# Zero rows under a score contraction, and three value parts summed in PSUM: windowed attention with an expert gate

## The chip, the core and the metric

The kernel runs on one core of a Trainium2 chip. Its time is the device time of one execution in microseconds. TensorE (PE) multiplies and writes to PSUM, VectorE (DVE), ScalarE (ACT) and GpSimd (POOL) work element by element, and SyncE (SP) only issues transfers here. The profile shows TensorE's weight loads as an engine of their own, PEld.

## What is computed

For each of 8 sequences of 512 tokens with 128 features, in float32: a layer norm, attention with 16 heads of 8 features over the last 64 tokens, a layer of 16 experts (4 chosen a token) with a shared expert, and the product of the two added to the input.

```
xn = layernorm(x)
q, k, v = heads of xn @ Wq.T, xn @ Wk.T, xn @ Wv.T
scores = q . k[the last 64 positions] / sqrt(8)
s = (softmax(scores) @ v) as rows @ Wo.T
g = silu(experts(xn, chosen 4 of 16) + shared(xn))
x = x + s * g
```

## The kernel before

**Two parts.** The first part (up to about 270 us) makes q, k and v and the experts' output g for all 8 sequences, in 72 chunks of 128 hidden features (9 a sequence), in split arithmetic: each operand is a high and a low part, and a product is three matmuls (L961 to L963). q and k are also split, into three bfloat16 parts each. They go through scratch memory in HBM (parts_out) and come back as stacks: 6 products of parts x 8 features make 48 rows, so that one bfloat16 matmul with a contraction over 48 partitions gives a score of nearly full precision. The stacks k_stack and q_stack stand in two buffers each, unit 0 and 1, of half a sequence (4 blocks). k_stack 1 shares its memory ("shared" in the profile) with activations of the last two sequences, and both q_stacks share theirs with the router's intermediate values. The values v are three bfloat16 parts too, which stand side by side with a column of ones: 25 columns a head, in v_tok and then v_win.

**The attention part** takes 64 steps, one block of 64 queries each, 8 a sequence. The first 8 steps and the last 6 are written out, and a hardware loop of 8 steps runs between them. Each engine has its own instruction stream, in the order in which the code writes it; semaphores alone tie them together. In step j TensorE does:
- scores(j): for each of two halves of the heads a mask matmul (512 columns, L1102) that opens a bank of PSUM, and 8 score matmuls (L1104). A half waits (prob_ok) for the exponential that read the same bank two steps earlier.
- values(j-3): for 8 pairs of heads the product of probabilities and v_win, once with the high part of the probabilities (p_hi, L1136) and once with the low part (p_lo, L1137), both into 50 columns of ps_pv.
- shift(j-1): 32 matmuls (L1118) that take each row's maximum off the scores.
- an output projection (L1147) or a transpose back (L1151), the transpose of the normalised rows of step j-4 (L1142), and the transpose of the maxima (L1111).

ScalarE takes the exponential of each half (L632), copies transposed rows (L649) and makes p_hi (L639); GpSimd makes p_lo (half_block, L506). VectorE takes the two halves' row maxima (row_max, L870), the reciprocal of the denominators (L894), the sum of the three value parts (value_sum, L898), minus the maximum (L877, L883, L887), the normalisation (L905) and the gate or the residual (L913, L918).

**Names on other engines.** SyncE's load_stack fills the first 48 rows of a stack's buffer. The loads for unit 1 of the first sequence wait for up_ok, which says that TensorE is through with the shared memory. GpSimd's low_part (L473) makes the low part of each chunk's hidden values in the first part, and pass2_constants puts the attention's constants between those.

Of the kernel before, what the change touches and what calls it, by code (L numbers as in the profile page):

```python
# [17 lines left out]
P = 128  # L18
# [16 lines left out]
BLK = WINDOW  # L35
# [6 lines left out]
PARTS = 3  # L42
VC = PARTS * HD + 1
UNIT = SEQ // 2
UNIT_BLOCKS = UNIT // BLK

# [18 lines left out]
def build(nc, x, wq, wk, wv, wo, gate_k, gate_b, w_gate, w_up, w_down, sw_gate, sw_up, sw_down, out):  # L65
# [8 lines left out]
    with ctx:  # L74
# [6 lines left out]
        def wait(eng, s, v):  # L81
# [86 lines left out]
        y_out = work[:, 2 * SEQ:3 * SEQ].rearrange("p (t d) -> p t d", d=D)  # L168
        o_sum = sb("o_sum", [P, HEADS, HD], f32)
        o_rec = sb("o_rec", [P, HEADS], f32)  # L170
# [16 lines left out]
            ("stats_ok", "aggr_ok", "std_ok", "rstd_ok", "xn_ok", "centred_ok"))  # L187
        var_ok, power_ok = sem("var_ok"), sem("power_ok")
        identb_ok, wt_ok, wt_hi_ok, wt_split = (sem(n) for n in ("identb_ok", "wt_ok", "wt_hi_ok", "wt_split"))
# [18 lines left out]
        prob_ok, phi_ok, plo_ok, pv_ok = sem("prob_ok"), sem("phi_ok"), sem("plo_ok"), sem("pv_ok")  # L208
        osum_ok, orec_ok, onorm_ok, ot_ok, otc_ok = (sem(n) for n in ("osum_ok", "orec_ok", "onorm_ok", "ot_ok", "otc_ok"))
        att_ok, z_ok, zt_ok, y_done = (sem(n) for n in  # L210
# [9 lines left out]
        def heads_view(ap):  # L220
            return ap.rearrange("p (t h d) -> p t h d", t=TILES, h=HEADS)

        def loop(eng, body, n):
# [33 lines left out]
        def _(sp):  # L257
# [113 lines left out]
        def _(pool):  # L371
# [16 lines left out]
            then(nc.gpsimd.memset(c_tok[:, :, :].rearrange("p t e -> p (t e)").bitcast(f32), 0.0))  # L388
            nc.gpsimd.memset(v_tok[:, :, :, VC - 1:VC], 1.0).then_inc(const_ok, 1)
            then(nc.gpsimd.memset(power[:, :], -0.5))  # L390
# [52 lines left out]
            def pass2_constants(c):  # L443

                b, f = divmod(c, CHUNKS)
                if b == 2 and f % 2 == 0 and f // 2 < PIECES:
                    rows_of_halves(f // 2)
                if b == 3 and f == 0:
                    window_masks()

            def part3(n, b):
                pool.wait_ge(part2_ok[n], b + 1)
                if n < 2:
                    nc.gpsimd.tensor_tensor(qk_part[n][:, 2, :], rest[n], qk_part[n][:, 1, :], ALU.subtract).then_inc(part3_ok[n], 1)
                else:
                    nc.gpsimd.tensor_tensor(v_tok[:, :, :, 2 * HD:3 * HD], heads_view(rest[2]), v_tok[:, :, :, HD:2 * HD],
                                            ALU.subtract).then_inc(part3_ok[2], 1)
# [34 lines left out]
            for c in range(ALL_CHUNKS):  # L492
# [6 lines left out]
                pass2_constants(c)  # L499
            low_part(ALL_CHUNKS - 1, ALL_CHUNKS - 1)  # L500


# [12 lines left out]
        def _(act):  # L515
# [22 lines left out]
            def part1(n, b, src):  # L538
                act.wait_ge(proj_ok[n], b + 1)
                wait(act, scr_out[n], 16 * b * WRITES[n])  # L540
                if n < 2:
                    nc.scalar.activation(qk_part[n][:, 0, :], src[:, :], ACT.Copy,
                                         scale=HD ** -0.5 if n == 0 else 1.0).then_inc(part1_ok[n], 1)
                else:
                    nc.scalar.copy(v_tok[:, :, :, 0:HD], heads_view(src[:, :])).then_inc(part1_ok[n], 1)

            def part2(n, b):
                act.wait_ge(rest_ok[n], b + 1)
                if n < 2:
                    nc.scalar.copy(qk_part[n][:, 1, :], rest[n]).then_inc(part2_ok[n], 1)  # L550
                else:
                    nc.scalar.copy(v_tok[:, :, :, HD:2 * HD], heads_view(rest[2])).then_inc(part2_ok[n], 1)

# [109 lines left out]
        def _(dve):  # L663
# [141 lines left out]
            def part_rest(n, b, src):  # L805
# [5 lines left out]
                elif n == 1:  # L811
                    nc.vector.tensor_tensor(rest[n], src[:, :], qk_part[n][:, 0, :], ALU.subtract).then_inc(rest_ok[n], 1)
                else:
                    nc.vector.tensor_tensor(heads_view(rest[n]), heads_view(src[:, :]), v_tok[:, :, :, 0:HD], ALU.subtract).then_inc(rest_ok[n], 1)

# [74 lines left out]
            def denominator(j, p):  # L890
                wait(dve, onorm_ok, j)
                dve.wait_ge(pv_ok, HALVES * (j + 1))
                o = ps_pv[p][:, 0:HEADS * VC].rearrange("p (h c) -> p h c", c=VC)
                nc.vector.reciprocal(o_rec[:, :], o[:, :, VC - 1]).then_inc(orec_ok, 1)  # L894

            def value_sum(j, p):
                o = ps_pv[p][:, 0:HEADS * VC].rearrange("p (h c) -> p h c", c=VC)
                nc.vector.tensor_reduce(o_sum[:, :, :], o[:, :, 0:PARTS * HD].rearrange("p h (n d) -> p h d n", n=PARTS),  # L898
                                        AX.X, ALU.add).then_inc(osum_ok, 1)
# [21 lines left out]
            def step(b, k, first=False, tail=False):  # L921
# [34 lines left out]
        def _(pe):  # L956
# [136 lines left out]
            def scores(b, k):  # L1093
# [3 lines left out]
                for h in range(HALVES):  # L1097
# [24 lines left out]
            def values(b, j, m):  # L1122
# [5 lines left out]
                for h in range(HALVES):  # L1128
                    at = (j * HALVES + h) % PBUFS
                    pe.wait_ge(plo_ok, m * HALVES + h + 1)  # L1130
                    for pr in range(PAIRS):
                        pos = h * POS + 2 * pr
                        dst = ps_pv[p][:, pos * VC:(pos + 2) * VC]
                        v = v_win[u][:, j % 2, j % UNIT_BLOCKS // 2, pos * VC:(pos + 2) * VC]
# [77 lines left out]
```

## Time and profile before

| | |
|---|---|
| median of 3 runs | 486.73 us (482.39 to 487.36) |
| profiled execution | 483.52 us, span 481.8 us |
| granted TensorE clock, mean | 0.939 |
| busy: PE, DVE, ACT, POOL | 86%, 77%, 61%, 65% |
| matmuls, weight loads | 5405, 5468 |

The span runs from the first to the last instruction that the profile shows; 1.7 us of the execution's own time lie around it. A busy share is a mean over both parts.

### The profile page before, as it was taken

The numbers are of one execution on the slowest core, as the hardware profiler recorded it, in microseconds if no ns is written. First come the engines' busy times: TensorE is split into PE (matmuls) and PEld (weight loads), VectorE is DVE, ScalarE is ACT, GpSimd is POOL, SyncE is SP. The second block draws the span as 40 slices with busy tenths as digits, with TensorE's granted clock in tenths as the row PEclk, the third lists the DMA queues.
The fourth block names the chain that finished last, engine by engine and source line by source line (L and its number), as shares of the span: only waits on it lengthen the run. The fifth ranks groups of instructions, "written<-read, shape, count | busy, mean of one in ns | idle before, by whom it ended". The sixth has DMA issues, their size and how long they took to land.

```text
span 481.8 us, 15414 instructions
## 1 busy us (share of the span) xinstructions
PE 413.1 (86%) x5405; PEld 322.7 (67%) x5468; DVE 368.9 (77%) x945; ACT 293.5 (61%) x621; POOL 315.1 (65%) x285
## 2 busy tenths in 40 slices
PE   2726697968799999999999889899898989998984
PEld 1614475747477777777777667677777777777773
DVE  6796776587955555565656689799999999999993
ACT  4232323444355565656565578678887878788883
POOL 7852933543599866656565576667777777777773
PEclk9855978997899999999999999899999999999996
DMA  7971000023142424247624646648383838383500
GB/s 181 218 212 35 1 0 3 0 65 95 44 140 65 139 65 139 65 140 146 201 64 140 139 81 118 117 90 147 89 144 81 152 69 154 74 157 73 113 11 24
DMA packets 57313, 48.08 MB, mean 100 GB/s; under 512 B 14401, under 2 KB 53697, under 8 KB 55745
## 3 DMA queue, kind: packets, MB, share of 16 engines
q1 hardware_dynamic: 57280, 47.68, 43.4%
q8 instruction: 17, 0.28, 0.3%
q14 instruction: 16, 0.12, 0.1%
HBM read 24.85 MB, written 22.81 MB: 99 GB/s over the span
## 4 chain that ended last, share of the span: by engine, by line
PE 66%; DVE 6%; issue 5%; POOL 4%; ACT 2%; POOLq 0%; ACTq 0%; DVEq 0%
PE bank L1118 10%; PE bank L1104 10%; PE bank L961 9%; PE bank L962 9%; PE bank L963 9%; PE bank L1102 4%; PE bank L1136 4%; PE bank L1137 3%; PE bank L1052 2%; PE bank L1147 2%; POOL h_lo L473 2%; POOL head_row L425 1%; PE bank L1111 1%; PE bank L1142 1%; ACT sil L632 1%
## 5 line engine op out<-in xcount | busy, mean ns | idle before, releaser
L473 POOL TENSOR_TENSOR h_lo<-hid,h_hi 128x512 fp32r<-128x512 f32 x72 | 93.2, 1297 | 85.8 <-ACT h_hi L604 84.9
L850 DVE TENSOR_TENSOR sil<-sil,bank 128x512 f32<-128x512 f32 x64 | 43.9, 687 | 65.5 <-PE bank L963 52.2
L506 POOL TENSOR_TENSOR work<-sil,work 128x512 f16<-128x512 f32 x64 | 72.9, 1160 | 32.0 <-ACT work L639 32.0
L506 POOL TENSOR_TENSOR work<-hid,work 128x512 f16<-128x512 f32 x64 | 72.8, 1158 | 27.6 <-ACT work L639 27.1
L870 DVE TRANSPOSE_TENSOR_REDUCE mx<-bank 128x16 f32<-128x512 f32 x128 | 84.4, 697 | 6.5 <-PE bank L1104 3.6
L599 ACT ACTIVATE sil<-bank 128x512 f32<-128x512 f32 x72 | 43.1, 599 | 58.0 <-PE bank L963 57.3
L1118 PE MATMUL bank<-nm,head_row 128*128 128x32 bf16 x2048 | 61.0, 176 | 0.1
L1118 PEld LDWEIGHTS bank<-nm,head_row 128*128 128x128 bf16 x2048 | 55.8, 96 | 0.3 <-DVE nm L887 0.2
L604 ACT CAST h_hi<-hid 128x512 fp32r<-128x512 f32 x72 | 44.1, 612 | 12.1 <-DVE hid L848 7.1
L853 DVE TENSOR_TENSOR hid<-sil,bank 128x512 f32<-128x512 f32 x64 | 43.9, 687 | 5.0 <-PE bank L1052 2.8
L632 ACT ACTIVATE hid<-bank 128x512 f32<-128x512 f32 x64 | 34.7, 594 | 19.2 <-PE bank L1118 15.1
L632 ACT ACTIVATE sil<-bank 128x512 f32<-128x512 f32 x64 | 34.7, 595 | 18.5 <-PE bank L1118 18.5
L1136 PE MATMUL bank<-v_win,work 128*128 128x50 bf16 x512 | 36.2, 186 | 3.3 <-POOL work L506 2.5
L961 PE MATMUL bank<-h_hi,dn_hi 128*128 128x512 f32 x72 | 37.4, 519 | 1.4 <-POOL h_lo L473 1.3
L639 ACT CAST work<-hid 128x512 f16<-128x512 f32 x64 | 36.4, 616 | 0.7
L639 ACT CAST work<-sil 128x512 f16<-128x512 f32 x64 | 36.4, 616 | 0.7
L1137 PE MATMUL bank<-v_win,work 128*128 128x50 bf16 x512 | 35.4, 184 | 0.2 <-issue 0.2
L1104 PE MATMUL bank<-q_stack,shared 48*128 48x64 bf16 x512 | 26.4, 192 | 9.9 <-issue 7.8
L1136 PEld LDWEIGHTS bank<-v_win,work 128*128 128x128 f16 x512 | 28.9, 96 | 7.2 <-ACT work L649 3.2
L1104 PE MATMUL bank<-q_stack,k_stack 48*128 48x64 bf16 x512 | 25.9, 191 | 9.1 <-ACT sil L632 5.5
L898 DVE TENSOR_REDUCE o_sum<-bank 128x128 f32<-128x384 f32 x64 | 31.7, 495 | 0.0
L905 DVE TENSOR_TENSOR o_norm<-o_sum,o_rec 128x128 f32<-128x128 f32 x64 | 30.7, 480 | 0.3 <-issue 0.2
(200 smaller groups left out, 1074.3 us busy)
## 6 DMA issues: line engine op xcount, KB each, us to landing
v_win<-v_scr SPq DMA_DIRECT2D x16, 400.0 KB, 3.2
q_stack<-q_scr SPq DMA_DIRECT2D x16, 384.0 KB, 7.4
k_stack<-k_scr SPq DMA_DIRECT2D x8, 480.0 KB, 5.8
shared<-k_scr SPq DMA_DIRECT2D x8, 480.0 KB, 5.9
v_scr<-v_tok SPq DMA_DIRECT2D x8, 400.0 KB, 2.6
q_scr<-qk_part SPq DMA_DIRECT2D x16, 192.0 KB, 2.4
x_all<-in_L_attn_x SPq DMA_DIRECT2D x8, 256.0 KB, 4.1
q_scr<-qk_part SPq DMA_DIRECT2D x16, 128.0 KB, 2.3
```

Source lines behind the costliest of these rows:

```text
L473: nc.gpsimd.tensor_tensor(h_lo[h][:, :], hid[h][:, :], h_hi[h][:, :].bitcast(f32), ALU.subtract).then_inc(hlo_ok, 1)
L506: nc.gpsimd.tensor_tensor(p_lo[k], prob[k][:, :], p_hi[k], ALU.subtract).then_inc(plo_ok, 1)
L604: nc.scalar.copy(h_hi[c % HBUFS][:, :], hid[c % HBUFS][:, :]).then_inc(hhi_ok, 1)
L632: nc.scalar.activation(prob[at][:, :], ps_s[at][:, :], ACT.Exp).then_inc(prob_ok, 1)
L639: nc.scalar.copy(p_hi[at], prob[at][:, :]).then_inc(phi_ok, 1)
L850: nc.vector.tensor_tensor(s, s, ps_u[c % 2][:, :], ALU.mult).then_inc(su_ok, 1)
L870: nc.vector.tensor_reduce(mx[k % 2][:, h * 2 * POS:(h + 1) * 2 * POS], ps_s[(k * HALVES + h) % SBANKS][:, :].rearrange("p (n q) -> p n q", ...
L961: mm(dst, a_hi, b_hi, start=start, stop=False)
L1104: last = mm(dst[:, pos * BLK:(pos + 1) * BLK], k_stack[u][0:ROWS, head, at:at + 2 * BLK], q_stack[u][0:ROWS, head, at:at + BLK], start=Fal ...
L1118: last = mm(ps_s[(k * HALVES + h) % SBANKS][:, cols], head_row[:, h * 2 * POS + row, :], nm[k % 2][:, :], start=False, stop=True, skip_gro ...
L1136: mm(dst, p_hi[at][:, cols], v, start=True, stop=False)
L1137: last = mm(dst, p_lo[at][:, cols], v, start=False, stop=True)
```

## The change

The score matmuls contract over all 128 partitions instead of 48; the partitions below the 48 hold zeros in both stacks, which GpSimd writes once with four memsets and which the loads leave alone. A new semaphore, zero_ok, holds the first loads of each unit until then. The values' layout becomes part 0, ones, part 1, part 2 (v_part), and each pair of heads takes five matmuls into 18 columns of ps_pv, each accumulating on the last: three parts of v with p_hi, two with p_lo. Before, p_lo met all three parts. So PSUM holds the sum, value_sum and its buffer o_sum are gone, and normalise reads PSUM.

```
+OC = HD + 1
+PART_AT = (0, OC, OC + HD)
...
+            sp.wait_ge(zero_ok, 2)
             load_stack(0, 0, None)
...
-            sp.wait_ge(up_ok, ALL_CHUNKS)
+            sp.wait_ge(zero_ok, 3)
             load_stack(0, 1, None)
...
+                if b == 4 and f == 0:
+                    then(nc.gpsimd.memset(k_stack[0].rearrange("r h t -> r (h t)").bitcast(f32), 0.0))
+                if b == 4 and f in (4, 8):
+                    pool.wait_ge(c3_ok, len(ROUTE_GROUPS))
+                    nc.gpsimd.memset(q_stack[f // 8][:, :, :].rearrange("r h t -> r (h t)").bitcast(f32), 0.0).then_inc(zero_ok, 1)
...
             low_part(ALL_CHUNKS - 1, ALL_CHUNKS - 1)
+            pool.wait_ge(up_ok, ALL_CHUNKS)
+            nc.gpsimd.memset(k_stack[1].rearrange("r h t -> r (h t)").bitcast(f32), 0.0).then_inc(zero_ok, 1)
...
             def normalise(j, p):
-                dve.wait_ge(osum_ok, j + 1)
                 dve.wait_ge(orec_ok, j + 1)
                 wait(dve, ot_ok, j - 1)
+                o = ps_pv[p][:, 0:HEADS * OC].rearrange("p (a h c) -> p a h c", h=2, c=OC)
                 nc.vector.tensor_tensor(o_norm[p][:, :].rearrange("p (h a d) -> p a h d", h=2, d=HD),
-                                        o_sum[:, :, :].rearrange("p (a h) d -> p a h d", h=2),
+                                        o[:, :, :, 0:HD],
...
                     denominator(m, p)
-                    value_sum(m, p)
...
-                        last = mm(dst[:, pos * BLK:(pos + 1) * BLK], k_stack[u][0:ROWS, head, at:at + 2 * BLK],
-                                  q_stack[u][0:ROWS, head, at:at + BLK], start=False, stop=True, skip_group_check=True)
+                        last = mm(dst[:, pos * BLK:(pos + 1) * BLK], k_stack[u][:, head, at:at + 2 * BLK],
+                                  q_stack[u][:, head, at:at + BLK], start=False, stop=True, skip_group_check=True)
...
-                        mm(dst, p_hi[at][:, cols], v, start=True, stop=False)
-                        last = mm(dst, p_lo[at][:, cols], v, start=False, stop=True)
+                        mm(dst, p_hi[at][:, cols], v[:, :, 0:OC], start=True, stop=False, skip_group_check=True)
+                        mm(dst[:, :, 0:HD], p_hi[at][:, cols], v[:, :, PART_AT[1]:PART_AT[2]], start=False, stop=False, skip_group_check=True)
+                        mm(dst[:, :, 0:HD], p_hi[at][:, cols], v[:, :, PART_AT[2]:VC], start=False, stop=False, skip_group_check=True)
+                        mm(dst, p_lo[at][:, cols], v[:, :, 0:OC], start=False, stop=False, skip_group_check=True)
+                        last = mm(dst[:, :, 0:HD], p_lo[at][:, cols], v[:, :, PART_AT[1]:PART_AT[2]], start=False, stop=True, skip_group_check=True)
```

TensorE's stream in a step of the attention before, from the first half's mask to the values of the first two pairs of heads (shapes are partitions x columns of the output):

```order
L1102 MATMUL bank<-ident_q,mask_t 128x512
L1104 MATMUL bank<-q_stack,shared 128x64 x8
L1102 MATMUL bank<-ident_q,mask_t 128x512
L1104 MATMUL bank<-q_stack,shared 128x64 x8
L1136 MATMUL bank<-v_win,work 128x50
L1137 MATMUL bank<-v_win,work 128x50
L1136 MATMUL bank<-v_win,work 128x50
L1137 MATMUL bank<-v_win,work 128x50
```

And the same place now, from the first half's mask to the values of the first pair:

```order
L1108 MATMUL bank<-ident_q,mask_t 128x512
L1110 MATMUL bank<-q_stack,shared 128x64 x8
L1108 MATMUL bank<-ident_q,mask_t 128x512
L1110 MATMUL bank<-q_stack,shared 128x64 x8
L1142 MATMUL bank<-v_win,work 128x18
L1143 MATMUL bank<-v_win,work 128x2x8
L1144 MATMUL bank<-v_win,work 128x2x8
L1145 MATMUL bank<-v_win,work 128x18
L1146 MATMUL bank<-v_win,work 128x2x8
```

Two matmuls a pair of heads have become five narrower ones, at the same place between the scores and the shift; masks and scores stand as before.

VectorE's stream in a step of the attention before, from the row maxima on (L877, L883 and L887 are minus the maximum, L918 the residual):

```order
L870 TENSOR_REDUCE mx<-bank 128x16 x2
L894 RECIPROCAL o_rec<-bank 128x16
L898 TENSOR_REDUCE o_sum<-bank 128x128
L877 TENSOR_REDUCE nm_f<-bank 32x32
L905 TENSOR_TENSOR o_norm<-o_sum,o_rec 128x8x2x8
L883 CAST nm<-nm_f 32x32
L918 TENSOR_TENSOR work<-bank,x_all 128x128
L887 TENSOR_TENSOR nm<-nm_f,nm 32x32
```

And now:

```order
L882 TENSOR_REDUCE mx<-bank 128x16 x2
L906 RECIPROCAL o_rec<-bank 128x16
L889 TENSOR_REDUCE nm_f<-bank 32x32
L912 TENSOR_TENSOR o_norm<-bank,o_rec 128x8x2x8
L895 CAST nm<-nm_f 32x32
L925 TENSOR_TENSOR work<-bank,x_all 128x128
L899 TENSOR_TENSOR nm<-nm_f,nm 32x32
```

One instruction is gone, and the normalisation takes its first operand from a bank of PSUM.

GpSimd's stream now, in the chunks of the fifth sequence (h_lo is the low part of a chunk's hidden values):

```order
L483 TENSOR_TENSOR h_lo<-hid,h_hi 128x512 x2
L456 MEMSET k_stack 128x2560
L483 TENSOR_TENSOR h_lo<-hid,h_hi 128x512 x2
L464 TENSOR_TENSOR qk_part<-work,qk_part 128x512
L483 TENSOR_TENSOR h_lo<-hid,h_hi 128x512 x2
L464 TENSOR_TENSOR qk_part<-work,qk_part 128x512
L459 MEMSET q_stack 128x2048
```

The memsets stand between the chunks' subtractions; the one of k_stack 1 stands behind the last of them and ahead of the attention's first.

## Rows read from the trace of the kernel before

**Rows 1.** Chain of waits, 150 to 262 us: shares by line.
```profile
by line: PE bank L961 30.9%; PE bank L962 30.5%; PE bank L963 30.2%; PE bank L1052 7.9%; PE bank L1025 0.8%
```

**Rows 2.** Chain of waits, 300 to 400 us: shares by line.
```profile
by line: PE bank L1118 25.5%; PE bank L1104 23.4%; PE bank L1102 10.0%; PE bank L1136 9.9%; issue 9.0%; PE bank L1137 6.5%; PE bank L1147 5.1%; ACT sil L632 3.0%; PE bank L1142 3.0%; PE bank L1111 2.9%; PE bank L1151 1.7%; ACTq L85 0.2%
```

**Rows 3.** Timeline, a step, TensorE and ScalarE: start, us, engine, line, work [idle before].
```profile
352.27 0.87 PEld L1118 LDWEIGHTS bank<-nm,head_row 128*128 128x128 bf16 x32
352.30 0.95 PE L1118 MATMUL bank<-nm,head_row 128*128 128x32 bf16 x32
352.96 1.09 ACT L632 ACTIVATE hid<-bank 128x512 f32<-128x512 f32 x2 [0.50 <-PE bank L1118]
...
353.61 0.10 PEld L1102 LDWEIGHTS bank<-ident_q,mask_t 128*128 128x128 bf16 x1
...
353.94 0.29 PEld L1104 LDWEIGHTS bank<-q_stack,k_stack 48*128 48x128 bf16 x8 [0.23 <-issue]
...
354.27 0.10 PEld L1102 LDWEIGHTS bank<-ident_q,mask_t 128*128 128x128 bf16 x1
...
354.59 0.29 PEld L1104 LDWEIGHTS bank<-q_stack,k_stack 48*128 48x128 bf16 x8 [0.23 <-issue]
...
354.93 0.10 PEld L1136 LDWEIGHTS bank<-v_win,work 128*128 128x128 f16 x1
...
355.33 0.87 PEld L1118 LDWEIGHTS bank<-nm,head_row 128*128 128x128 bf16 x32
...
356.13 0.14 PEld L1151 LDWEIGHTS bank<-ident,work 128*128 128x128 f32 x1
...
356.67 0.10 PEld L1102 LDWEIGHTS bank<-ident_q,mask_t 128*128 128x128 bf16 x1 [0.17 <-ACT sil L632]
```

**Rows 4.** Busy time by stretch: A:B length, PE, PEld, DVE, ACT, POOL, clock, DMA.
```profile
153.00:157.00 4.00, 4.00 (x19) 3.03 (x17) 2.64 (x4) 3.11 (x6) 3.13 (x12) 1.00 0.33 81
...
380.00:404.44 24.44, 22.31 (x545) 18.33 (x548) 23.62 (x72) 19.81 (x48) 18.14 (x16) 1.00 0.60 112
```

**Rows 5.** Timeline, expert part, TensorE's matmuls.
```profile
231.22 0.39 PE L963 MATMUL bank<-shared,up_lo 128*128 128x512 f32 x1
231.45 0.39 PE L1052 MATMUL bank<-c_part,expert_row 80*128 80x512 bf16 x1
...
231.91 0.40 PE L962 MATMUL bank<-h_lo,dn_hi 128*128 128x512 f32 x1
```

**Rows 6.** Timeline, the step of rows 3, GpSimd and VectorE.
```profile
352.10 2.27 POOL L506 TENSOR_TENSOR work<-sil,work 128x512 f16<-128x512 f32 x2 [0.79 <-ACT work L639]
...
353.36 0.49 DVE L898 TENSOR_REDUCE o_sum<-bank 128x128 f32<-128x384 f32 x1
...
354.03 0.49 DVE L905 TENSOR_TENSOR o_norm<-o_sum,o_rec 128x128 f32<-128x128 f32 x1
...
355.04 1.31 DVE L870 TRANSPOSE_TENSOR_REDUCE mx<-bank 128x16 f32<-128x512 f32 x2
```

**Rows 7.** Instructions of line 905, 300 to 460 us: ns min/median/max.
```profile
L905 DVE TENSOR_TENSOR o_norm<-o_sum,o_rec x51: 268/494/649, 301.5 to 459.3; 128x128 f32<-128x128 f32 x51
```

**Rows 8.** Groups of GpSimd's instructions: busy us, mean ns, idle before.
```profile
L388 POOL MEMSET c_tok<- 128x1280 f32 x1 | 1.2, 1165 | 0.1
```

**Rows 9.** Timeline, GpSimd, first and last of nine operations.
```profile
153.23 0.20 POOL L429 MEMSET mask_t<- 128x128 bf16 x1
...
156.67 0.12 POOL L441 MEMSET nm<- 128x32 bf16 x1
```

**Rows 10.** Timeline, unit 1's loads and first scores; landing time from the page.
```profile
269.12 0.59 SPq L320 DMA_DIRECT2D shared<-k_scr  x1
269.75 0.42 SPq L321 DMA_DIRECT2D q_stack<-q_scr  x1
...
279.58 0.29 PEld L1104 LDWEIGHTS bank<-q_stack,shared 48*128 48x128 bf16 x8 [0.24 <-issue]
...
q_stack<-q_scr SPq DMA_DIRECT2D x16, 384.0 KB, 7.4
```

**Rows 11.** Timeline, TensorE's weight loads, first turn of the loop.
```profile
309.87 0.09 PEld L1104 LDWEIGHTS bank<-q_stack,shared 48*128 48x128 bf16 x1 [1.63 <-issue]
```

More of the change, by code:

```diff
@@ L168, in build @@
         y_out = work[:, 2 * SEQ:3 * SEQ].rearrange("p (t d) -> p t d", d=D)
-        o_sum = sb("o_sum", [P, HEADS, HD], f32)
         o_rec = sb("o_rec", [P, HEADS], f32)
@@ L187, in build @@
             ("stats_ok", "aggr_ok", "std_ok", "rstd_ok", "xn_ok", "centred_ok"))
-        var_ok, power_ok = sem("var_ok"), sem("power_ok")
+        var_ok, power_ok, zero_ok = sem("var_ok"), sem("power_ok"), sem("zero_ok")
         identb_ok, wt_ok, wt_hi_ok, wt_split = (sem(n) for n in ("identb_ok", "wt_ok", "wt_hi_ok", "wt_split"))
@@ L208, in build @@
         prob_ok, phi_ok, plo_ok, pv_ok = sem("prob_ok"), sem("phi_ok"), sem("plo_ok"), sem("pv_ok")
-        osum_ok, orec_ok, onorm_ok, ot_ok, otc_ok = (sem(n) for n in ("osum_ok", "orec_ok", "onorm_ok", "ot_ok", "otc_ok"))
+        orec_ok, onorm_ok, ot_ok, otc_ok = (sem(n) for n in ("orec_ok", "onorm_ok", "ot_ok", "otc_ok"))
         att_ok, z_ok, zt_ok, y_done = (sem(n) for n in
@@ L221, in heads_view, with v_part @@
             return ap.rearrange("p (t h d) -> p t h d", t=TILES, h=HEADS)
+        def v_part(n):
+            return v_tok[:, :, :, PART_AT[n]:PART_AT[n] + HD]
         def loop(eng, body, n):
@@ L388, in _ @@
             then(nc.gpsimd.memset(c_tok[:, :, :].rearrange("p t e -> p (t e)").bitcast(f32), 0.0))
-            nc.gpsimd.memset(v_tok[:, :, :, VC - 1:VC], 1.0).then_inc(const_ok, 1)
+            nc.gpsimd.memset(v_tok[:, :, :, HD:OC], 1.0).then_inc(const_ok, 1)
             then(nc.gpsimd.memset(power[:, :], -0.5))
@@ L455, in part3 @@
                 else:
-                    nc.gpsimd.tensor_tensor(v_tok[:, :, :, 2 * HD:3 * HD], heads_view(rest[2]), v_tok[:, :, :, HD:2 * HD],
+                    nc.gpsimd.tensor_tensor(v_part(2), heads_view(rest[2]), v_part(1),
                                             ALU.subtract).then_inc(part3_ok[2], 1)
@@ L544, in part1 @@
                 else:
-                    nc.scalar.copy(v_tok[:, :, :, 0:HD], heads_view(src[:, :])).then_inc(part1_ok[n], 1)
+                    nc.scalar.copy(v_part(0), heads_view(src[:, :])).then_inc(part1_ok[n], 1)
             def part2(n, b):
@@ L551, in part2 @@
                 else:
-                    nc.scalar.copy(v_tok[:, :, :, HD:2 * HD], heads_view(rest[2])).then_inc(part2_ok[n], 1)
+                    nc.scalar.copy(v_part(1), heads_view(rest[2])).then_inc(part2_ok[n], 1)
             def tokens_high(b):
@@ L813, in part_rest @@
                 else:
-                    nc.vector.tensor_tensor(heads_view(rest[n]), heads_view(src[:, :]), v_tok[:, :, :, 0:HD], ALU.subtract).then_inc(rest_ok[n], 1)
+                    nc.vector.tensor_tensor(heads_view(rest[n]), heads_view(src[:, :]), v_part(0), ALU.subtract).then_inc(rest_ok[n], 1)
             def tokens_low(b):
@@ L892, in denominator @@
                 dve.wait_ge(pv_ok, HALVES * (j + 1))
[L893 to L899, printed above, removed]
+                o = ps_pv[p][:, 0:HEADS * OC].rearrange("p (h c) -> p h c", c=OC)
+                nc.vector.reciprocal(o_rec[:, :], o[:, :, HD]).then_inc(orec_ok, 1)
             def normalise(j, p):
-                dve.wait_ge(osum_ok, j + 1)
                 dve.wait_ge(orec_ok, j + 1)
                 wait(dve, ot_ok, j - 1)
+                o = ps_pv[p][:, 0:HEADS * OC].rearrange("p (a h c) -> p a h c", h=2, c=OC)
                 nc.vector.tensor_tensor(o_norm[p][:, :].rearrange("p (h a d) -> p a h d", h=2, d=HD),
-                                        o_sum[:, :, :].rearrange("p (a h) d -> p a h d", h=2),
+                                        o[:, :, :, 0:HD],
                                         o_rec[:, :].rearrange("p (a h) -> p a h", h=2).unsqueeze(3).to_broadcast([P, HEADS // 2, 2, HD]),
@@ L1132, in values @@
                         pos = h * POS + 2 * pr
-                        dst = ps_pv[p][:, pos * VC:(pos + 2) * VC]
-                        v = v_win[u][:, j % 2, j % UNIT_BLOCKS // 2, pos * VC:(pos + 2) * VC]
+                        dst = ps_pv[p][:, pos * OC:(pos + 2) * OC].rearrange("p (h c) -> p h c", c=OC)
+                        v = v_win[u][:, j % 2, j % UNIT_BLOCKS // 2, pos * VC:(pos + 2) * VC].rearrange("p (h c) -> p h c", c=VC)
                         cols = slice(pr * P, (pr + 1) * P)
-                        mm(dst, p_hi[at][:, cols], v, start=True, stop=False)
-                        last = mm(dst, p_lo[at][:, cols], v, start=False, stop=True)
+                        mm(dst, p_hi[at][:, cols], v[:, :, 0:OC], start=True, stop=False, skip_group_check=True)
[3 more added lines that the diff above has]
+                        last = mm(dst[:, :, 0:HD], p_lo[at][:, cols], v[:, :, PART_AT[1]:PART_AT[2]], start=False, stop=True, skip_group_check=True)
                     last.then_inc(pv_ok, 1)
```

## The prediction

> **What bounds the kernel now.** I read the chain of waits first. Until about 263 us the program runs its first part (projections, router, experts), and from 150 to 262 us the chain is TensorE's matmuls and nothing else [rows 1]. Of that part the change only touches what GpSimd does beside it. After that comes attention, 64 steps of one 64-token block each, and there the chain is TensorE's too: mostly the shift (L1118), the scores (L1104), their masks (L1102) and the values (L1136, L1137), 9% "issue" and 3% exponentials [rows 2]. So I went to the timeline of one step [rows 3].
>
> In it TensorE's weight loads follow one another almost without a hole. Call the start of the shift T. The exponentials start at T + 0.69 (352.27 to 352.96), the first mask at T + 1.34 (353.61; the next step's at 356.67, again T + 1.34, and its row says ScalarE released it). From there to the values it is 1.32 (354.93), the values take 0.40 (to 355.33), and the next shift begins: 3.06 a step. The ring is shift, exponentials, scores, values, shift: TensorE and ScalarE, with VectorE outside it. VectorE however is the fullest engine: 23.62 of 24.44 us busy in eight steps [rows 4]. It has 2.95 us of work for 3.06, so whoever reads the busy table alone would call it the bound. What speaks against that is that no step of the ring in [rows 3] waits for a VectorE row.
>
> **Rates on the ring.** The shift's 32 pairs of weight load and matmul, 32 columns each, take 0.80 (355.33 to 356.13), 25 ns a pair. The values' 16 pairs, 50 columns each, take 0.40, also 25 ns. Eight score pairs of 64 columns span 0.29 from first start to last end, one being 0.10 long, so (0.29 - 0.10) / 7 = 27 ns [rows 3]. A pair's price hardly hangs on its columns in this range.
>
> **Scores with 128 rows.** Each half-block is a mask matmul (512 columns, 128 rows) and eight score matmuls with 48 rows. From mask to first score it takes 0.33 and 0.32, with 0.23 "issue" idle before the score's load; from first score to what follows 0.33 and 0.34, where eight at 27 ns need 0.22 [rows 3]. So there is a gap at both changes of row count. In the experts' part a 512-column matmul with 80 rows stands between 128-row ones, and there one starts every 0.23 (231.22, 231.45, and two more by 231.91) [rows 5]: no gap. I therefore expect mask to first score to take 0.24 and the eight scores 0.22, which saves 0.09 + 0.11 + 0.08 + 0.12 = 0.40 a step. The Trainium skill says, in "TensorEngine Tiling (Array Packing)", Key Properties, that changing the tiling mode drains TensorE, and lists a mode of 64 rows. The rows agree (48 rows have gaps, 80 rows none), and by it the sum is the same.
>
> Part of the saving is not had: the second mask needs the bank that the second exponential frees. That one ends at T + 0.69 + 1.09 = T + 1.78, and with a release of 0.05 to 0.1 the mask goes at T + 1.84, where TensorE alone would be there at 1.34 + 0.24 + 0.22 = T + 1.80. The values then start at 1.84 + 0.24 + 0.22 = T + 2.30 instead of T + 2.66.
>
> **Values by five matmuls.** A pair of heads now takes five matmuls instead of two, and every matmul brings its own weight load, as the shift's 32 of each show [rows 3]. So 40 pairs instead of 16. No row shows 16 or 18 columns. The nearest is the shift with 32, at 25 ns, and from 50 down to 32 columns nothing was gained; I take 25 ns, 1.00 us a step. Upwards the bound is 35 ns, downwards 13 (half the 27 of 64 columns, no row comes near it). The next shift starts at T + 3.30. **The step goes from 3.06 to 3.30, +0.24 us.** As the values stand between the scores and the shift, no cover hides them.
>
> The Trainium skill's page "PSUM — Partial Sum Buffer", Specifications, speaks against this edit: it gives 8-byte cachelines and says that any non-contiguous access pattern slows matmuls significantly. Four of the five matmuls write two runs of 8 or start at odd words. No run here shows such a write. By the row of 25 ns the sum is +0.24 a step; by the rule it would be more, and that is the rival of slow writes below.
>
> **VectorE.** The sum over three parts (L898) goes: 0.49 us a step [rows 6]. The normalisation (L905) took 0.49 there and ended 0.15 after GpSimd's subtraction (352.10 + 2.27 = 354.37, against 354.52); over the steps it takes 268 to 649 ns [rows 6, 7]. Reading its first operand from PSUM, it should take about 0.27. VectorE's work falls to 2.95 - 0.49 - 0.22 = 2.24 us a step. This is worth nothing as long as TensorE's ring is 3.30; it only moves VectorE's chain further from it. The row maximum started at 355.04 with nothing free before it [rows 6]; it will now wait for scores, and the minus maximum is ready about 0.7 before the shift needs it.
>
> **The memsets.** GpSimd zeroes k_stack 0 (2560 words a partition), both q_stacks (2048) in the expert part and k_stack 1 (2560) after it. The 1280-word memset took 1165 ns [rows 8], so 2.3 and 1.9 us. The first three fall between subtractions that TensorE uses three chunks later. A run of nine small operations at 153.23 to 156.8 held GpSimd 3.5 us at one stretch [rows 9], and TensorE was busy for all 4.00 us of 153 to 157 [rows 4], and from 150 to 262 nothing else is on the chain [rows 1]: cost 0, and without that cover 6.1 us at most. The fourth lies on GpSimd behind the last expert subtraction, and SyncE's load of unit 1 waits for it: it was issued at 269.12 [rows 10], and would be some 2.5 us later, and with it the q_stack load queued behind it. The load of q_stack lands in 7.4 us, and the first score of unit 1 was at 279.58 [rows 10]: 269.75 + 2.5 + 7.4 = 279.65. Cost 0 to 0.6. GpSimd's first attention subtraction comes later than the memset's end, so that one is free.
>
> **Code.** A loop turn of eight steps grows from 69 to 93 pairs a step. In the first turn a score load once waited 1.63 us with no semaphore ahead of it [rows 11], which I read as instructions arriving late; a third more of them may add 0 to 1.5.
>
> **The sum.** 61 steps have both scores and values: 61 x 0.24 = 14.6. The first three have no values and save 0.35 each: -1.0. The last three have no scores; +0.3 for the last half's values against -0.5 for the sum on VectorE: about 0. Unit 1 and code: +0.7. In all +14.3 on the profiled execution's 483.52 us, 497.8. That execution was 3.2 under the median of 486.73, and on the median it would be 501.0. I say 499, between them.
>
> **Rivals.**
> - The gaps stay, since they belong to the 48x64 form or to something else than the rows, so the change doesn't do what it says: +0.60 a step for the values alone, 61 x 0.60 = 37, some 521. For it: no row shows a 128-row, 64-column score. Against it: the 80-row matmul. 6%.
> - Slow writes: the strided PSUM targets raise the pair to 30 ns, +0.20 x 64 = 13 more, 512; at 35 ns 525. For it: no row has such a target, and the rule above. Against it: 25 ns has room for 50 columns of contiguous writing, so 18 could be 2.5 times slower each and still fit. 14%.
> - Faster: the narrow matmuls are issued quicker than 25 ns. It decides at (3.06 - 2.30) / 40 = 19 ns; at 13 ns the step is 2.30 + 0.52 = 2.82, -0.24 x 61 = -15, 471, which VectorE's 2.24 would allow. For it: 27 ns at 64 columns against 25 at 50, so columns count a little. Against it: 32 columns are as dear as 50. 6%.
> - No change to speak of, a pair at 18 to 21 ns, or VectorE's 0.7 us worth more than I see: 483 to 490. 8%.
> - My forecast, 492 to 506: 66%.
>
> **How the numbers follow.** About 1% (4.9 us) is what a measurement of this kernel can tell from no change: its own runs lie 482.39 to 487.36. Slower is the forecast, the first and the second rival, less 3% for a forecast that comes out small: 83%. Same 10%, faster 7%. The range leaves out the faster rival, the case of stuck gaps and the dear end of the slow writes: 489 to 514.
>
> **What would show it.** In the profile after: no "issue" idle before the score loads, and mask to first score 0.24; value pairs 25 ns apart, 1.0 us from first to last; the second mask released by ScalarE; shifts 3.30 apart; no o_sum, VectorE at about 70% in the loop, its row maxima waiting for TensorE. I am wrong if the value pairs come closer than 19 ns, if the gaps are still there, or if the first expert part is longer than before.

## The result, and the profile after

The changed kernel takes 602.68 us (median; 599.25 to 606.98) against 486.29 of the kernel before on the same chip, a ratio of 1.2416 [1.2303, 1.2529]. Forecast were 499. The direction was right and the size was far off: its span is 597.5 us, 115.7 over the 481.8 of before. Medians here and below are over all executions, ratios over those at undisturbed clocks alone, of which one kernel below has too few.

First the page of the changed kernel: the busy times, the queue that carries instructions (packets, MB, share of 16 engines), and the chain.

```profile
PE 449.1 (75%) x6941; PEld 370.1 (62%) x7004; DVE 335.9 (56%) x881; ACT 294.1 (49%) x621; POOL 323.3 (54%) x289
...
q8 instruction: 74, 1.21, 1.0%
...
PE 58%; issue 18%; DVE 4%; POOL 3%; ACT 2%; POOLq 0%; ACTq 0%; DVEq 0%
```

TensorE's and VectorE's shares have both fallen, and 18% of the chain is "issue": an engine that waits for nothing the profile shows. The kernel before made 17 instruction packets, 0.28 MB:

```profile
q8 instruction: 17, 0.28, 0.3%
```

The shares of the chain by line tell where the issue time is, for 150 to 262 us and then 300 to 400 us:

```profile
by line: PE bank L968 30.5%; PE bank L969 30.4%; PE bank L967 30.4%; PE bank L1058 7.9%; PE bank L1031 0.8%
...
by line: issue 34.1%; PE bank L1124 15.8%; PE bank L1110 14.2%; PE bank L1108 5.7%; PE bank L1146 4.2%; PE bank L1144 4.0%; PE bank L1143 3.9%; PE bank L1145 3.9%; PE bank L1142 3.8%; PE bank L1156 3.4%; PE bank L1117 1.8%; PE bank L1151 1.
```

The expert part is as in [rows 1], TensorE alone. In attention a third of the chain is issue, where [rows 2] had 9%. The list of waits (us in total, times, longest) puts it on two lines:

```profile
PEld bank L1108 <- issue: 71.9, 7, 12.8
...
PEld bank L1142 <- issue: 16.4, 6, 3.2
```

Six of the seven on L1108 are 11.39 to 12.82 us long, 71.6 together, and lie at the head of each of the six later turns of TensorE's loop: the mask of block 0 (mask_first). The six on L1142 lie in the middle of the first six turns; the last turn has none there, and why is open. The timeline of weight loads shows such a head, the next two steps (value rows left out but for a first and a last), and how the engine restarts:

```profile
426.72 0.10 PEld L1108 LDWEIGHTS bank<-ident_q,mask_first 128*128 128x128 bf16 x1 [11.50 <-issue]
...
427.12 0.47 PEld L1110 LDWEIGHTS bank<-q_stack,k_stack 128*128 128x128 bf16 x7 [0.28 <-issue]
...
430.87 0.10 PEld L1108 LDWEIGHTS bank<-ident_q,mask_t 128*128 128x128 bf16 x1
430.88 0.49 PEld L1110 LDWEIGHTS bank<-q_stack,k_stack 128*128 128x128 bf16 x8
431.36 0.10 PEld L1108 LDWEIGHTS bank<-ident_q,mask_t 128*128 128x128 bf16 x1
431.37 0.49 PEld L1110 LDWEIGHTS bank<-q_stack,k_stack 128*128 128x128 bf16 x8
431.79 0.10 PEld L1142 LDWEIGHTS bank<-v_win,work 128*128 128x128 f16 x1
...
432.79 0.10 PEld L1146 LDWEIGHTS bank<-v_win,work 128*128 128x128 f16 x1
432.81 0.87 PEld L1124 LDWEIGHTS bank<-nm,head_row 128*128 128x128 bf16 x32
...
434.15 0.10 PEld L1108 LDWEIGHTS bank<-ident_q,mask_t 128*128 128x128 bf16 x1 [0.27 <-ACT sil L644]
```

From 430.87 on the step is the one that was forecast: mask to mask 0.49 where [rows 3] had 0.66, no idle time before the scores, 40 value pairs from 431.79 to 432.81, and the mask 1.34 after the shift. The restart is slower, as the busy time by stretch shows (length, PE, PEld, DVE, ACT, POOL, granted clock, DMA share, GB/s):

```profile
415.20:426.70 11.50, 0.30 (x3) 0.02 (x1) 1.00 (x5) 2.16 (x6) 3.06 (x3) 0.56 0.49 85
426.72:428.37 1.65, 1.25 (x17) 1.10 (x18) 0.49 (x1) 0.00 (x0) 0.00 (x0) 0.50 0.04 10
428.37:430.87 2.50, 2.50 (x81) 2.39 (x79) 1.20 (x3) 0.65 (x2) 0.00 (x0) 0.64 0.00 0
430.87:434.15 3.28, 3.23 (x94) 2.77 (x93) 2.50 (x8) 2.51 (x7) 1.74 (x2) 1.00 0.03 5
```

After 11.50 us without work TensorE has a granted clock of 0.50 (1.2 GHz), and 1.00 (2.4 GHz) again from 430.87. So a turn, 384.04 to 426.72, takes 42.68 us: eight steps at 3.28 (26.24), the stalls of 11.50 and 2.59, and 2.35 more, which I put to the lower clock behind the stalls (1.81 to 2.52 in the five turns from head to head, 2.12 in the mean). Over the span: 61 x 0.22 = 13.4, less the 1.0 forecast for the first steps, 71.6 + 16.4 = 88.0 for stalls, 6 x 2.12 = 12.7 for the clock, and 2.9 more for two earlier "issue" waits, at 281.06 and 306.86 (2.70 and 2.54 us, where the kernel before has 0.68 and 1.63). That is some 116 for the 115.7.

For [rows 4] the changed kernel has these; the first stretch is untouched, in the second every engine has idle time:

```profile
153.00:157.00 4.00, 4.00 (x19) 2.88 (x17) 2.46 (x4) 3.10 (x6) 3.13 (x12) 1.00 0.28 69
380.00:404.44 24.44, 18.05 (x484) 16.37 (x491) 13.66 (x42) 12.70 (x30) 9.94 (x9) 0.81 0.36 69
```

### The profile page after: what moved, and what is told of

It is laid out like the page before. It is cut to its first block, busy times and chain, and to the rows that moved or that the text cites. A ratio compares the mean times of both kernels' runs of the same rounds, so it can differ in the third digit from the quotient of the medians.

```text
span 597.5 us, 18418 instructions
## 1 busy us (share of the span) xinstructions
PE 449.1 (75%) x6941; PEld 370.1 (62%) x7004; DVE 335.9 (56%) x881; ACT 294.1 (49%) x621; POOL 323.3 (54%) x289
## 4 chain that ended last, share of the span: by engine, by line
PE 58%; issue 18%; DVE 4%; POOL 3%; ACT 2%; POOLq 0%; ACTq 0%; DVEq 0%
PE bank L1124 9%; PE bank L1110 8%; PE bank L967 7%; PE bank L968 7%; PE bank L969 7%; PE bank L1108 3%; PE bank L1146 2%; PE bank L1144 2%; PE bank L1143 2%; PE bank L1142 2%; PE bank L1145 2%; PE bank L1156 2%; PE bank L1058 2%; POOL h_lo L483 2%; POOL head_row L430 1%
## 5 line engine op out<-in xcount | busy, mean ns | idle before, releaser
L518 POOL TENSOR_TENSOR work<-hid,work 128x512 f16<-128x512 f32 x64 | 72.9, 1160 | 116.5 <-ACT work L651 115.7
L1110 PE MATMUL bank<-q_stack,k_stack 128*128 128x64 bf16 x512 | 28.8, 205 | 75.5 <-issue 73.0
L1146 PE MATMUL bank<-v_win,work 128*128 128x16 bf16 x512 | 68.5, 172 | 15.9 <-issue 15.9
L1142 PE MATMUL bank<-v_win,work 128*128 128x18 bf16 x512 | 69.3, 174 | 2.1 <-ACT work L661 2.0
L1144 PE MATMUL bank<-v_win,work 128*128 128x16 bf16 x512 | 68.7, 172 | 0.0
L1143 PE MATMUL bank<-v_win,work 128*128 128x16 bf16 x512 | 68.7, 172 | 0.0
L1145 PE MATMUL bank<-v_win,work 128*128 128x18 bf16 x512 | 68.7, 172 | 0.0
L1142 PEld LDWEIGHTS bank<-v_win,work 128*128 128x128 f16 x512 | 50.3, 98 | 19.5 <-issue 16.4
L889 DVE TENSOR_REDUCE nm_f<-bank 32x32 f32<-32x128 f32 x64 | 17.8, 279 | 61.5 <-PE bank L1117 61.5
L1143 PEld LDWEIGHTS bank<-v_win,work 128*128 128x128 f16 x512 | 50.4, 98 | 0.0
L1144 PEld LDWEIGHTS bank<-v_win,work 128*128 128x128 f16 x512 | 49.9, 98 | 0.0
L1145 PEld LDWEIGHTS bank<-v_win,work 128*128 128x128 f16 x512 | 49.9, 98 | 0.0
L1146 PEld LDWEIGHTS bank<-v_win,work 128*128 128x128 f16 x512 | 49.9, 97 | 0.0
```

What stands on the lines that cost most here:

```text
L518: nc.gpsimd.tensor_tensor(p_lo[k], prob[k][:, :], p_hi[k], ALU.subtract).then_inc(plo_ok, 1)
L1110: last = mm(dst[:, pos * BLK:(pos + 1) * BLK], k_stack[u][:, head, at:at + 2 * BLK], q_stack[u][:, head, at:at + BLK], start=False, stop=T ...
L1142: mm(dst, p_hi[at][:, cols], v[:, :, 0:OC], start=True, stop=False, skip_group_check=True)
L1143: mm(dst[:, :, 0:HD], p_hi[at][:, cols], v[:, :, PART_AT[1]:PART_AT[2]], start=False, stop=False, skip_group_check=True)
L1144: mm(dst[:, :, 0:HD], p_hi[at][:, cols], v[:, :, PART_AT[2]:VC], start=False, stop=False, skip_group_check=True)
L1145: mm(dst, p_lo[at][:, cols], v[:, :, 0:OC], start=False, stop=False, skip_group_check=True)
```

## The experiments

The theory after the result was that TensorE's loop body had become too long to stay near the engine and is fetched again each turn; the first rival, that the narrow or strided matmuls, the zero rows or the data do it. All runs are beside the kernel before on the same chip; stalls are TensorE's at turn heads.

| kernel | median us | ratio to before | packets | head stalls us |
|---|---|---|---|---|
| changed | 602.68 | 1.2416 [1.2303, 1.2529] | 74 | 11.4 to 12.8 |
| changed, loop written out | 524.30 | 1.0801 [1.0720, 1.0883] | 55 | none |
| 128 rows alone | 477.17 | 0.9838 [0.9753, 0.9924] | 17 | none |
| values alone | 629.00 | 1.2954 [1.2837, 1.3071] | 74 | 11.6 to 12.4 |
| before, loop written out | 495.38 | 1.0049 [0.9992, 1.0106] | 43 | none |
| short body, narrow values | 488.03 | 1.0010 [0.9964, 1.0056] | 17 | none |
| long body, wide values | 523.72 | 1.0746 [1.0685, 1.0807] | 20 | none |
| three matmuls a pair | 482.56 | 0.9900 [0.9845, 0.9955] | 18 | none |
| four matmuls a pair | 487.80 | 1.0032 [0.9996, 1.0067] | 19 | none |
| changed, 16 pairs ahead | 501.16 | 1.0329 [1.0246, 1.0412] | 20 | none |
| changed, 64 pairs ahead | 499.67 | 1.0287 [1.0182, 1.0392] | 20 | none |
| changed, 112 pairs ahead | 505.87 | 1.0421 [1.0315, 1.0526] | 21 | none |
| changed, 128 pairs ahead | 604.77 | none (485.96 before; 586.41 to 608.75) | 75 | 11.3 to 12.3 |
| changed, 72 pairs behind | 603.86 | 1.2438 [1.2334, 1.2543] | 74 | 12.0 to 12.8 |
| long body, wide values, 144 behind | 523.03 | 1.0797 [1.0710, 1.0885] | 21 | none |
| long body, wide values, 56 ahead | 631.28 | 1.2982 [1.2880, 1.3084] | 74 | 11.6 to 12.2 |

**The loop written out.** In the changed kernel and in the one before:

```diff
-            with pe.Fori(1, BATCH) as b:
+            for b in range(1, BATCH):
```

> The changed kernel with TensorE's hardware loop of eight steps written out, all 64 steps in a row; the arithmetic and the order of the matmuls are the same. Theory (code): the changed loop body is too long to stay with the engine, and every turn fetches it again, with some 11.5 to 12.8 us of issue at the head of each turn and 2 to 3 us in its middle. Written out there is no jump back: no stall above 4 us anywhere, a step of 3.3 us as in the turns' quiet stretches, and 500 to 515 us in all. Rival (data): what TensorE waits for at the head of a turn is a load or a semaphore that the profile puts down to issue; then the stalls of 11 us stay at the same steps and the time stays near 600 us.

> The kernel before with TensorE's loop written out: what it costs to read 64 steps of code in a row instead of the same eight steps seven times. Theory (code): straight code is fetched ahead and costs a stall of 1 to 3 us now and then; 487 to 500 us. If reading in a row were as dear as the turns of the changed kernel (11 us for eight steps), it would be 560 us or more.

The same work without the jump back: 524.30, the long stalls gone, 67% of the loss with them, and steps of 3.28 us. It was 9 us over the 500 to 515 expected: every step's code is now met for the first time, and stalls of 0.8 to 2.6 us stand across the former loop. The kernel before, written out, can't be told from no change by its ratio; but the ratio rests on four of ten executions (486.25 to 492.81), and the other six took 494.90 to 505.67. The data are refuted as the cause; the jump is part of it.

**One part alone.** The 128 rows with their memsets, and the five matmuls with 48 rows:

```diff
-                        mm(dst[...], k_stack[u][0:ROWS, head, ...], q_stack[u][0:ROWS, head, ...], ...)
+                        mm(dst[...], k_stack[u][:, head, ...], q_stack[u][:, head, ...], ...)
```

> The kernel before with the score contraction over 128 rows alone (memsets and their waits with it); values, value_sum and normalise as before, so TensorE has as many instructions as before. Theory (code): no refetching, 17 or so instruction packets of queue q8; the gaps between masks and scores close, TensorE's ring needs 2.70 us a step and VectorE's 2.95 now holds it; some 61 x 0.1 = 6 us less than before, 475 to 484 us. Rival (rows): the zero rows or the memsets themselves cost the time, then 550 us and more with stalls at the turns.

> The kernel before with the five narrow matmuls and the sum in PSUM alone; scores over 48 rows, no memsets. Theory (code): the loop body is as long as in the changed kernel, so the stalls of 11 to 13 us at each turn stay, and with the gaps at the scores the step is 3.65 us: 605 to 625 us. Rival (rows): without the zero rows the stalls are gone and the time is 515 to 525 us.

The zero rows make the kernel faster, by 0.8 to 2.5%: the best version here. VectorE then holds the loop, 38.59 of 40 us busy from 320 to 360:

```profile
320.00:360.00 40.00, 38.63 (x958) 31.65 (x959) 38.59 (x123) 33.93 (x81) 30.26 (x28) 1.00 0.67 130
```

TensorE's 38.63 is no smaller, so it is the waits that decide. In this stretch TensorE waits for VectorE's row maxima (L878) 11 times, 3.0 us in all, and for its minus maximum 4 times, 0.8 us; VectorE's maxima wait for TensorE once, 0.2 us.

The values alone bring all of the stalls; 629.0 is a little over the range given. So it is the values edit, by its code or by its matmuls.

**Length or kind.** First narrow value matmuls in a short body: 14 of the 16 score matmuls and 10 of the 32 shift matmuls of a step are left out, so the output is no longer the kernel's.

```diff
-                    for row in range(2 * POS):
+                    for row in range(11):
...
-                    for pos, head in enumerate(heads(h)):
+                    for pos, head in enumerate(heads(h)[:1]):
```

> Leaves out 14 of the 16 score matmuls and 10 of the 32 shift matmuls of a step (so the scores of 14 heads are only the mask), and keeps the five narrow value matmuls of a pair, all waits and all work of the other engines. 69 pairs of load and matmul a step, as in the kernel before. Theory (TensorE's loop body has become too long to stay, and is fetched anew each turn): no stall of 11 to 13 us at a turn's head, instruction packets near 17, a step of 3.30 - 14 x 0.027 - 10 x 0.025 = 2.67 us, so about 483.5 - 61 x 0.39 = 460 us. Rival (the narrow matmuls or their strided PSUM writes themselves make TensorE stall): the stalls stay, 6 x 14 us, and the time is above 530 us.

No stalls, so the narrow matmuls as such stand free. But 460 was expected and 488.03 measured. Its timeline shows why:

```profile
412.73 0.10 PEld L1108 LDWEIGHTS bank<-ident_q,mask_t 128*128 128x128 bf16 x1 [0.37 <-ACT hid L644]
...
413.11 0.10 PEld L1142 LDWEIGHTS bank<-v_win,work 128*128 128x128 f16 x1 [0.26 <-POOL work L518]
```

The scores that I left out had stood beside the second exponential and GpSimd's low part of the probabilities: TensorE now waits for both, and the step stays at 3.09.

In the kernel before, 24 pairs more:

```diff
+                    for n in range(12):
+                        mm(dst[:, n * 32:(n + 1) * 32], mask[:, :], ident_q[...][:, n * 32:(n + 1) * 32], start=True, stop=True)
```

> The kernel before with 24 more pairs a step, each 32 columns of the mask written ahead of the mask matmul that overwrites them, so the result is as before. 93 pairs a step, as in the changed kernel, and values in two contiguous matmuls. Theory (body too long): a stall of 11 to 13 us at the head of each turn, about 74 instruction packets, 483.5 + 62 x 0.60 + about 88 = 609 us, up to 640 with the lower clock that follows. Rival (narrow matmuls): no such stalls, 483.5 + 62 x 0.60 = 521 us.

523.72, on the rival's number: the same 93 pairs a step as the changed kernel, and no stall. The theory of mere length fell here. The run gave a measure too: 384 pairs more in the program (24 in each of the 8 steps ahead of the loop and the 8 of its body), 768 instructions, made 3 packets of 16.4 KB more, so 64 bytes an instruction and 256 instructions a packet.

**Fewer matmuls a pair.** Three (below) and four:

```diff
-                        mm(dst[:, :, 0:HD], p_hi[at][:, cols], v[:, :, PART_AT[2]:VC], ...)
-                        last = mm(dst[:, :, 0:HD], p_lo[at][:, cols], v[:, :, PART_AT[1]:PART_AT[2]], ...)
```

> The changed kernel with three value matmuls a pair: the products of the upper half of the probabilities with value part 3 and of the lower half with part 2 are left out. 77 pairs a step. Theory (body too long): 77 lies between a body that stays (69) and one that does not (93). If it stays, no head stall, about 17 packets and a step of 3.30 - 16 x 0.025 = 2.90 us, about 474 us; if not, stalls as in the changed kernel and about 560 us. Nothing in between. Rival (the narrow matmuls): stalls shrink in proportion, 24 of 40 matmuls, about 520 to 540 us.

> The changed kernel with four value matmuls a pair: the product of the lower half of the probabilities with value part 2 is left out. 85 pairs a step. Theory (body too long): either it stays, about 17 packets, a step of 3.10 us and about 487 us, or it does not, with head stalls of about 11 us, some 70 packets and about 585 us. Rival (the narrow matmuls): stalls in proportion, 32 of 40, about 560 us.

Neither stalls at the turns: 85 pairs stay. 487.80 is on the 487 expected; the three a pair are at 482.56 and not 474, with stalls of 1.37, 3.14 and 2.87 us at code met for the first time.

**The place of the loop.** If not length alone, then where the body stands. Counted in TensorE's program, a matmul as two instructions, the changed kernel has 3263 instructions ahead of the loop and 1554 in it: 12.75 blocks of 256, then 6.07. In these four the loop's body is the changed kernel's, with 4, 1, 8 and 7 pairs ahead of each of the 16 masks in the eight steps written out ahead of the loop (64, 16, 128 and 112 in all):

```diff
+                    for n in range(4 if isinstance(b, int) else 0):
+                        mm(dst[:, n * 32:(n + 1) * 32], mask[:, :], ident_q[...][:, n * 32:(n + 1) * 32], start=True, stop=True)
```

> The changed kernel with 64 more pairs ahead of the loop (four of 32 columns ahead of each mask of the first turn, overwritten by that mask); the loop's body is word for word that of the changed kernel. Theory (place): TensorE's program comes in 16 KB blocks (in the run with the long body 768 more instructions made 3 packets more, so 64 bytes an instruction and 256 in a block); the loop head can be jumped to without a fetch only if it is among the last eight blocks, two of them ahead of the block that is executed, or fewer where the program ends. Counted so, the loop here runs from 13.25 to 19.32 and the program ends at 20.61: blocks 13 to 20 are eight, the head is still there. No stall above 3 us, about 20 packets, 497.8 + 64 x 0.025 and some 3 to 7 for the first turn's fetches: 500 to 508 us. Rival (93 pairs with narrow matmuls are too long wherever they stand): stalls of 11 to 13 us, 74 packets, about 604 us.

> As the run with 64 pairs ahead of the loop, with 16 pairs. The loop runs from 12.87 to 18.94, the program ends at 20.23. Theory (place): at the loop's end blocks 13 to 20 are held, the head in block 12 is gone: stalls of 11 to 13 us, 74 packets, about 603 us. Rival (anything ahead of the loop helps, in proportion): a quarter of the gain of the 64 pairs, about 578 us.

And pairs behind the loop, in the changed kernel (3 repeats) and in the long body with wide values (6):

```diff
+                        for _ in range(extra):
+                            mm(dst, p_hi[at][:, cols], v[:, :, 0:OC], start=True, stop=True, ...)
```

> The changed kernel with 72 more pairs behind the loop (three repeats of a pair's first value matmul in each of the three last value steps). Theory (place): the loop stays at 12.75 to 18.82, the program ends at 20.67, the head is lost as in the changed kernel: stalls of 11 to 13 us, 74 packets, 604 us. Rival (a longer program as such, or its last block being filled, brings the relief): about 505 us.

> The kernel with the long body and wide value matmuls, 523.7 us without a stall, with 144 more pairs behind the loop, executed once. The loop stays at 13.31 to 19.38; the program ends at 21.23 instead of 20.11. Theory (place): at the loop's end block 21 is now fetched ahead, blocks 14 to 21 are held and the head in block 13 is gone: stalls of 11 to 13 us at every turn's head, about 75 packets, 523.7 + 3.6 + 6 x 14 = 611 us or more, though all that was added stands behind the loop. Rival (it is the narrow matmuls, or the body's length alone): no stalls, 523.7 + 3.6 = 527 us.

64 pairs of useless work took the time from 602.68 to 499.67, while 72 behind the loop changed nothing (603.86). But 16 pairs did it as well (501.16, expected 603), and 144 pairs behind the long body did not bring the stalls (523.03, expected 611). So the first form of this theory, in which the end of the program counts, fell. What fits all the runs so far: the loop's code is gone at the jump back when it touches eight blocks, and still there with seven. A body of 6.07 blocks touches eight only if its head lies in the last 0.07 of a block. The changed kernel's does so if about 0.2 of a block stands ahead of my count (12.95 to 19.02). Three runs, whose answers differ by this rule:

> The changed kernel with 128 pairs, 256 instructions of 64 bytes, ahead of the loop: just one 16 KB block more than the changed kernel has there, so the loop stands against the blocks as in the changed kernel. Theory (place, second form): a body of 1554 instructions is 6.07 blocks; it touches seven blocks, except where its head lies in the last 0.07 of a block, and then eight; seven stay between turns, eight don't. The changed kernel's loop then lies in that spot (the count of 12.75 for its head lacks some 0.2 that stands ahead of the program), and one whole block on it lies in it again: stalls of 11 to 13 us come back, about 75 packets, 602.7 + 3 = 606 us. Rival (more ahead of the loop relieves, however much): no stalls, 499.7 + 64 x 0.025 = 501 us.

> The changed kernel with 112 pairs ahead of the loop, 16 pairs (0.125 of a block) short of one whole block. Theory (place, second form): the head lies 0.125 ahead of the bad spot, seven blocks are touched: no stalls, about 21 packets, 501 us. Rival (the head may lie anywhere in the upper part of a block and still be lost): stalls, about 606 us.

> The kernel with the long body and wide value matmuls (523.7 us, no stalls), with 56 pairs ahead of the loop, so that its loop of the same 1554 instructions starts where the changed kernel's does against the blocks (one block further on). Theory (place, second form): stalls of 11 to 13 us at six turn heads, 20 + 54 = 74 packets or one more, 523.7 + 1.4 + 6 x 14 = 609 us or more, without one narrow matmul. Rival (it takes the narrow value matmuls as well): no stalls, 525 us.

All three came out by it. One whole block ahead brings the stalls back, 16 pairs less and they are gone; and the wide values, moved to that place, stall as the narrow ones did. The waits of that last kernel, in which no value matmul is changed, have the line of the pairs that stand ahead of its masks (six heads of 11.58 to 12.23 us, and six of 2.25 to 3.45 in the middle of a turn):

```profile
PEld bank L1105 <- issue: 89.2, 12, 12.2
```

With 64 pairs ahead, on the other hand, the changed kernel's timeline of weight loads at a turn's head is this:

```profile
402.11 0.87 PEld L1126 LDWEIGHTS bank<-nm,head_row 128*128 128x128 bf16 x32
...
403.45 0.10 PEld L1110 LDWEIGHTS bank<-ident_q,mask_first 128*128 128x128 bf16 x1 [0.27 <-ACT sil L644]
...
403.93 0.10 PEld L1110 LDWEIGHTS bank<-ident_q,mask_first 128*128 128x128 bf16 x1
...
405.39 0.87 PEld L1126 LDWEIGHTS bank<-nm,head_row 128*128 128x128 bf16 x32
```

The head's mask at 403.45 has no more than ScalarE's 0.27 before it, and the shifts start 3.28 apart. In its busy time by stretch TensorE is never idle and the clock stays at 1.00:

```profile
400.00:440.00 40.00, 40.00 (x1132) 34.63 (x1131) 29.77 (x97) 30.72 (x75) 27.83 (x25) 1.00 0.53 110
```

The refetch agrees with the packets: 74 are 20 for the program and 54 more, nine for each of six turns. Eight would be the blocks that the loop touches. What the ninth is stays open: the block ahead fits the changed kernel, but in the kernel of the waits above the program, counted in the same way, ends at 20.75, short of such a block. The Trainium skill, "Runtime: NRT & Kernel Launch", Instruction fetch mechanics, says that TensorE holds 128 KiB of instructions, refilled in order in 16 KiB blocks, and that a taken branch whose target isn't in a window of two pages forces a fetch before execution goes on. The traces fit eight such blocks, if one of them is needed beside the loop: a loop on seven jumps back at no cost, one on eight pays 11.3 to 12.8 us at each jump. A window of two pages they don't fit, and the measurement decides: the loop before is 4.57 blocks long, ran seven turns and made 17 packets in all.

One rival is left. All runs that moved the loop have the same 1554 instructions in its body, so a head in the last 0.07 of a block always goes with an end just behind the start of one. A shorter loop at such a place was not run; that the number of blocks decides, and not the place of head or end against a block's edge, is inferred.

## Why the prediction was wrong, step by step

**Code, the step that failed.** I had put "a third more of them may add 0 to 1.5" from the one wait of 1.63 us in [rows 11], as if it grew with the number of pairs. It is a step. As long as the loop stays, the term is some 4 to 6 us of waits at code met for the first time (16, 64 and 112 pairs ahead) where the kernel before had 2.3. When the loop does not stay, 71.6 us at the heads, 13.2 in the middle of the later turns and some 13 of lower clock come on top. I had counted the pairs a step, 93, but not what the loop amounts to in blocks of code, nor where it stands in them. The page of before has 17 packets, 0.28 MB, for a TensorE program of 4380 instructions, 17.1 blocks: a loop with seven turns of the same 1170 had fetched them once. I left that line unread.

**The ring, right in size.** Step 3.30 forecast, 3.28 measured. The gaps at the change of row count went, as [rows 5] had let expect, and mask to mask is 0.49 where 0.24 + 0.22 were forecast. The rival in which they stay is refuted. One detail missed: it is not the second mask that ScalarE releases but the first one, with 0.27 idle before it in every other step; the second follows on TensorE alone.

**The values, right.** 40 pairs in 1.02 us (431.79 to 432.81), 25.5 ns each. The rivals of slow strided writes and of faster issue are both refuted. Three of the five matmuls write two runs of 8, not four as the prediction counted; the two of 18 columns are contiguous and start at even words. The rule from the Trainium skill's "PSUM — Partial Sum Buffer", Specifications, that the prediction weighed is not seen in the 25.5 ns of a pair. Since 50 columns fit into 25 ns too, a slower write could lie hidden below it.

**VectorE, right that its relief is worth nothing here.** It fell to 29.77 of 40 us in the kernel with 64 pairs ahead, 2.44 a step where 2.24 was forecast; the normalisation takes 0.27 as forecast. Its wait is not where it was put: the row maxima wait for TensorE 0.3 us of these 40, but the minus maximum (L889) waits 9.6 us for TensorE's transpose of the maxima. With the 128 rows alone VectorE holds the loop after all: the saving of 0.36 a step that TensorE would have had there comes down to 9 us in all.

**The memsets, nearly right.** k_stack's took 2243 ns (2.3 forecast), the expert part is unchanged, and SyncE's load of unit 1 is issued at 271.50 instead of 269.12 [rows 10]. The cost of that was put at 0 to 0.6; in the kernel with 128 rows alone the first mask of unit 1 waits longer:

```profile
279.37 0.10 PEld L1110 LDWEIGHTS bank<-ident_q,mask_t 128*128 128x128 bf16 x1 [1.52 <-DMA q_stack<-q_scr]
```

The same mask is at 279.24 in the kernel before. The last step ahead of it starts at 275.27 against 276.20 there, so the wait takes back what the first steps had gained: about 1 us, and not 0 to 0.6.

**The sum.** Without the refetch the forecast of 499 is close to what the moved kernels measure: 499.67, 501.16 and 505.87, of which 1.6, 0.4 and 2.8 are the added pairs. The edit itself loses some 3%, as 24 pairs on the ring cost more than the closed gaps give; the other 21 points came from where the longer code happened to lie, which nothing in the forecast had looked at.

## What to carry to other kernels

Before an edit lengthens an engine's loop, count its instructions, and read the page's instruction packets: if there are more than the program is long, the loop is fetched each turn, and its stalls stand as "issue" at the turn's head. When such a stall appears, move the loop by some 32 instructions before blaming the edit. Of this edit keep the rows, which pay by themselves, and not the narrow matmuls: on the engine that bounds the loop each costs its 25 ns however little it computes.

## What was not expected of the hardware

The whole difference between 602.68 and 501.16 us is 16 pairs, 32 instructions, that do nothing, ahead of a loop. A turn's two stalls, 14 us, cost some 2 us more, since the granted clock stands at 0.50 when work resumes behind the longer one. Written out, the same loop streams seven times as much code at 0.8 to 2.6 us for some of the blocks, so jumping to code that is gone costs far more than running on into code that is new. That 0.2 of a block stands ahead of the counted program is inferred from the runs and was not seen by itself; nor was the loop placed finely enough to find both edges of the bad place.
